# Choosing the experts' tokens in two halves: one during attention's late steps, one beside the gather

### What is the reference?

```python
h = _L0_tok_ref(x, L0_tok_W, L0_tok_b)                 # patches @ W + b
h = h + _L0_attn_ref(_layernorm(h, axis=-1), ...)      # 16 heads of 16, causal
h = h + _L0_ffn_ref(_layernorm(h, axis=-1), ...)
return h

def _L0_ffn_ref(X, Wr, Wqkv, Wo):
    k = min(max(T // SPARSITY, 2), T)                  # 49 // 8 = 6
    logits = jax.nn.sigmoid(jnp.einsum('bth,eh->bte', X, Wr))
    topk_vals, topk_I = jax.lax.top_k(logits.transpose(0, 2, 1), k)
    idx_flat = topk_I.reshape(B, E * k)
    Xg = jnp.take_along_axis(X, idx_flat[:, :, None], axis=1).reshape(B, E, k, H)
    QKV = jnp.einsum('beki,eij->bekj', Xg, Wqkv)
    ...  # rope by topk_I, attention among the 6 chosen tokens, times topk_vals, Wo
    return out.at[jnp.arange(B)[:, None], idx_flat].add(Xpre.reshape(B, E * k, H))
```

### What does the change do?

The operations of the choice become methods of a class `Selection`, of which there are two, one for 16 pairs each. The first half is chosen inside attention: the logits of pairs 0 to 15 are transposed in step 21, and the choice runs a few operations per step on VectorE and GpSimd from step 27 on, up to two parts of `chosen` in steps 32 and 33. The choice now orders -(1 + exp(-logit)) in place of the gate itself. The second half is chosen at the head of the routing block, while TensorE gathers quads 0 and 1. The gather has three sets of two banks, the angles have a bank of their own and leave through ScalarE in place of VectorE, and the loops over quads are written out. The last pair's normalised rows are made by VectorE in place of GpSimd; one of two `keep_clock_up` calls at attention's end and all but the last in the routing block are gone. Buffers of attention are shared with the later stages.

```diff
+class Selection:
...
+    def top(self, eng, k):
+        return eng.max(self.best[:, k * 8:(k + 1) * 8], self.rows[:, k * T:(k + 1) * T])
...
+    def rank_ties(self, eng, k):
+        return eng.tensor_tensor_scan(self.rank[:, k * T:(k + 1) * T], self.ties[:, k * T:(k + 1) * T], self.zeros,
+                                      0.0, ALU.add, ALU.add)
...
+class Shared:
...
+    def choose(self, eng, consts, part):
+        n = PAIRS * E // 4
+        return eng.tensor_tensor(view(self.patch_cols, 0, TOK, part * n * PS, [[PS, n], [1, PS]]),
+                                 view(self.code_cols, 0, TOK, part * n, [[1, n], [0, PS]]),
+                                 view(consts, 0, TOK, C_SLOT, [[0, n], [1, PS]]), ALU.is_equal)
...
 # build_attention, TensorE
+            def turn_logits():
+                wait(pe, act_lg, HALF)
+                wait(pe, dve_attn, FIRST_HALF - 2)
+                nc.tensor.transpose(row_bank, logits[0:TOK, 0:P], ident_tok).then_inc(pe_rows, 1)
...
+                if t == FIRST_HALF - 1:
+                    turn_logits()
                 if exists(t - 1, PAIRS):
                     inverse_sums(t - 1)
                     attend(t - 1)
-                if PAIRS < t < PAIRS + 3:
+                if t == CHOSEN:
+                    turn_codes()
+                if t == PAIRS + 1:
                     keep_clock_up(nc, consts, p_s, 4)
...
 # build_attention, VectorE, at the head of step t
+                if t == CHOSEN - 5:
+                    wait(dve, pool_neg, 1)
+                    for k in range(IMGS):
+                        pick.top(nc.vector, k).then_inc(dve_top, 1)
+                if t == CHOSEN - 4:
+                    wait(dve, dve_top, IMGS)
+                    pick.above_cut(nc.vector).then_inc(dve_cut, 1)
+                    pick.at_cut(nc.vector).then_inc(dve_cut, 1)
+                if t == CHOSEN - 3:
+                    wait(dve, dve_cut, 2)
+                    pick.count(nc.vector).then_inc(dve_count, 1)
+                    wait(dve, pool_zero, 1)
+                    for k in range(IMGS):
+                        pick.rank_ties(nc.vector, k).then_inc(dve_rank, 1)
+                if t == CHOSEN - 2:
+                    wait(dve, dve_rank, IMGS)
+                    wait(dve, pool_room, 1)
+                    pick.fitting(nc.vector).then_inc(dve_fit, 1)
+                if t == CHOSEN - 1:
+                    wait(dve, pool_taken, 2)
+                    for k in range(IMGS):
+                        pick.order_taken(nc.vector, k).then_inc(dve_order, 1)
...
+                    if u == PAIRS - 1:
+                        wait(dve, pool_rstd2, PAIRS)
+                        nc.vector.tensor_scalar(xn2_all[0:TOK, u * D:(u + 1) * D], h_all[0:TOK, u * D:(u + 1) * D],
+                                                moments2[0:TOK, 0:1], rstd2[0:TOK, 0:1], ALU.subtract, ALU.mult
+                                                ).then_inc(dve_xn2, 1)
...
+                if t == CHOSEN:
+                    wait(dve, act_codes, 1)
+                    shared.choose(nc.vector, consts, 0).then_inc(dve_chosen, 1)
+                if t == CHOSEN + 1:
+                    shared.choose(nc.vector, consts, 1).then_inc(dve_chosen, 1)
...
 # build_routing, TensorE
-            keep_clock_up(nc, consts, banks[0][0], 12)
-            pe.wait_ge(r_gate, 1)
...
-            keep_clock_up(nc, consts, banks[0][0], 20)
-            pe.wait_ge(r_code, 1)
...
-            keep_clock_up(nc, consts, banks[0][0], 6)
             def gather(q):
-                pe.wait_ge(r_chosen, q // (NQ // PARTS) + 1)
-                wait(pe, g_dve, (q - 1) * (DC + 1))
+                wait(pe, r_chosen, max(0, q // (NQ // 4) - 1))
+                wait(pe, a_angle, q)
+                nc.tensor.matmul(p_angle[:, 0:QC], consts[0:TOK, C_ROT:C_ROT + P],
+                                 chosen[0:TOK, q * QC:(q + 1) * QC], start=True, stop=True).then_inc(g_angle, 1)
+                wait(pe, g_dve, (q - 2) * DC)
...
+            nc.tensor.transpose(p_turn[:, 0:TOK], logits[0:TOK, P:2 * P], ident[0:TOK, 0:TOK]).then_inc(r_rowsT, 1)
+            gather(0)
+            gather(1)
+            pe.wait_ge(r_code, 1)
+            nc.tensor.transpose(p_turn[0:TOK, P:2 * P], pick.code, ident).then_inc(r_codeT, 1)
+            for q in range(2, NQ):
                 gather(q)
-            keep_clock_up(nc, consts, p_rows, 8)
+            keep_clock_up(nc, consts, p_turn, 8)
...
 # build_routing, VectorE: the second half's choice, then
+            pick.codes(nc.vector).then_inc(r_code, 1)
+            low_rows(0)
+            low_rows(1)
+            dve.wait_ge(r_cols, 1)
+            shared.choose(nc.vector, consts, 2).then_inc(r_chosen, 1)
+            low_rows(2)
+            shared.choose(nc.vector, consts, 3).then_inc(r_chosen, 1)
+            dve.wait_ge(r_exps, 1)
             nc.vector.tensor_scalar(gates[0:TOK, :], gates[0:TOK, :], 1.0, None, ALU.add).then_inc(r_one, 1)
+            low_rows(3)
             dve.wait_ge(r_one, 1)
             nc.vector.reciprocal(gates[0:TOK, :], gates[0:TOK, :]).then_inc(r_gate, 1)
+            for q in range(4, NQ):
+                low_rows(q)
```

More of the change, by code:

```diff
@@ L151, in last_tile, with __init__, sets, every @@
     return next(e for e in range(TILES) if tile_rows(e)[0] <= row < tile_rows(e)[1])
-def build_attention(nc, io, h_all, xn2_all, logits, consts):
+class Selection:
+    def __init__(self, tile, h):
+        def sets(n):
+            return tile[:, h * 686 + n * TOK:h * 686 + (n + 1) * TOK]
+        self.exps, self.rows, self.ties, self.rank, self.taken, self.order, self.code = (
+            sets(n) for n in range(7))
+        self.above = self.code
+        small = 2 * 686 + h * 20
+        self.best = tile[:, small:small + 16]
+        self.room = tile[:, small + 16:small + 18]
+        self.zeros = tile[:, 2 * 686 + 40:2 * 686 + 40 + T]
+    def every(self, block):
+        return view(block, 0, P, 0, [[T, IMGS], [1, T]])
+    def cut(self):
+        return view(self.best, 0, P, SLOTS - 1, [[8, IMGS], [0, T]])
+    def negated(self, eng):
+        return eng.tensor_scalar(self.rows, self.exps, -1.0, -1.0, ALU.mult, ALU.add)
+    def top(self, eng, k):
+        return eng.max(self.best[:, k * 8:(k + 1) * 8], self.rows[:, k * T:(k + 1) * T])
+    def above_cut(self, eng):
+        return eng.tensor_tensor(self.every(self.above), self.every(self.rows), self.cut(), ALU.is_gt)
+    def at_cut(self, eng):
+        return eng.tensor_tensor(self.every(self.ties), self.every(self.rows), self.cut(), ALU.is_equal)
+    def count(self, eng):
+        return eng.tensor_reduce(self.room, self.every(self.above), AX, ALU.add)
+    def rank_ties(self, eng, k):
+        return eng.tensor_tensor_scan(self.rank[:, k * T:(k + 1) * T], self.ties[:, k * T:(k + 1) * T], self.zeros,
+                                      0.0, ALU.add, ALU.add)
+    def room_left(self, eng):
+        return eng.tensor_scalar(self.room, self.room, -1.0, float(SLOTS), ALU.mult, ALU.add)
+    def fitting(self, eng):
+        return eng.tensor_tensor(self.every(self.taken), self.every(self.rank),
+                                 view(self.room, 0, P, 0, [[1, IMGS], [0, T]]), ALU.is_le)
+    def fitting_ties(self, eng):
+        return eng.tensor_tensor(self.taken, self.taken, self.ties, ALU.mult)
+    def all_taken(self, eng):
+        return eng.tensor_tensor(self.taken, self.taken, self.above, ALU.add)
+    def order_taken(self, eng, k):
+        return eng.tensor_tensor_scan(self.order[:, k * T:(k + 1) * T], self.taken[:, k * T:(k + 1) * T], self.zeros,
+                                      0.0, ALU.add, ALU.add)
+    def codes(self, eng):
+        return eng.tensor_tensor(self.code, self.order, self.taken, ALU.mult)
@@ new lines, with __init__ @@
+class Shared:
+    def __init__(self, nc, ctx):
+        self.patch_cols = ctx.enter_context(nc.sbuf_tensor("patch_cols", [P, 4 * KC * P], F32R))
+        self.raw_cols = ctx.enter_context(nc.sbuf_tensor("raw_cols", [P, 2 * KC * P], F32))
+        self.row_tiles = ctx.enter_context(nc.sbuf_tensor("row_tiles", [P, 3 * D], F32))
+        self.chosen = self.patch_cols[:, :].bitcast(F32)
+        self.picks = [Selection(self.raw_cols, h) for h in range(2)]
+        self.code_cols = self.row_tiles[:, 0:PAIRS * E]
+        self.gates = self.row_tiles[:, D:D + PAIRS * E]
+    def choose(self, eng, consts, part):
[3 more added lines that the diff above has]
+                                 view(consts, 0, TOK, C_SLOT, [[0, n], [1, PS]]), ALU.is_equal)
@@ L156, in build_attention @@
+def build_attention(nc, io, h_all, xn2_all, shared, logits, consts):
     with ExitStack() as ctx:
@@ L175, in build_attention @@
         mask_cols = sb("mask_cols", SC, BF16)
-        patches = [sb(f"patches{j}", KC * P) for j in range(2)]
-        patch_parts = [parts(f"patch{j}", KC * P) for j in range(2)]
-        h_tile = [sb(f"h_tile{j}", D) for j in range(3)]
```

(160 more changed lines are left out.)

54 lines of the change are left out of this document (18 added, 36 removed).

### What does the profiler show before the change?

How to read it: one execution, slowest core, us unless ns; L and a number is a source line. 1 busy time by engine, 2 the same in 40 slices (tenths; PEclk the granted TensorE clock), 3 DMA queues, 4 the chain that set the end, 5 groups by cost and what they waited for, 6 DMA issues and landing times. The chain is left out here.

```text
span 427.5 us, 12193 instructions
## 1 busy us (share of the span) xinstructions
PE 390.8 (91%) x4556; PEld 338.5 (79%) x4556; DVE 314.4 (74%) x729; ACT 204.9 (48%) x525; POOL 261.2 (61%) x235
## 2 busy tenths in 40 slices
PE   5968997899999999999899898997999889999896
PEld 2958896788888898798798677776988788987674
DVE  2566868888888888888888887894486576767364
ACT  3447265355454544544545444552113447665553
POOL 8797586888889888788785746645032364541000
PEclk9799999999999999999999999999799999999999
DMA  8751330021022112111000000000300312200044
GB/s 224 267 147 49 95 104 9 21 78 53 5 84 60 55 51 65 39 50 51 15 14 9 4 2 2 3 3 2 100 0 2 98 38 78 71 15 1 2 150 152
DMA packets 13779, 24.20 MB, mean 57 GB/s; under 512 B 1483, under 2 KB 9355, under 8 KB 13723
## 3 DMA queue, kind: packets, MB, share of 16 engines
q1 hardware_dynamic: 13723, 23.43, 18.1%
HBM read 17.00 MB, written 3.21 MB: 47 GB/s over the span
## 5 line engine op out<-in xcount | busy, mean ns | idle before, releaser
L637 ACT COPY probsT<-p_pT 128x392 f32<-128x392 f32 x64 | 28.0, 489 | 72.2 <-PE p_pT L385 72.2
L841 POOL TENSOR_TENSOR patch_lo<-patches,patch_hi 128x768 fp32r<-128x768 f32 x19 | 36.0, 1899 | 14.9 <-ACT patch_hi L577 14.9
L913 POOL TENSOR_TENSOR small<-small 98x1 f32<-98x1 f32 x32 | 18.1, 564 | 41.4 <-DVE small L813 41.4
L916 POOL TENSOR_SCALAR xn_all<-h_all,small 98x256 f32<-98x256 f32 x32 | 39.3, 1227 | 3.3
L766 DVE TENSOR_REDUCE row_max<-p_s 128x16 f32<-128x784 f32 x32 | 31.1, 972 | 12.8 <-PE p_s L365 12.8
L385 PE MATMUL p_pT<-consts,probs 128*128 128x128 f32 x256 | 34.9, 279 | 3.0 <-issue 3.0
L385 PEld LDWEIGHTS p_pT<-consts,probs 128*128 128x128 f32 x256 | 27.4, 141 | 12.5 <-issue 12.4
L646 ACT ACTIVATE probs<-scores 128x392 f32<-128x392 f32 x64 | 30.9, 532 | 9.4 <-DVE scores L771 9.4
L870 POOL TENSOR_SCALAR xn<-h_tile,small 128x256 f32<-128x256 f32 x26 | 32.4, 1246 | 2.7
L771 DVE TENSOR_TENSOR scores<-p_s,row_max 128x392 f32<-128x392 f32 x64 | 33.2, 561 | 1.1
L394 PE MATMUL p_mix<-w_proj,attnT 128*98 128x256 f32 x128 | 33.0, 380 | 0.5 <-DVE attnT L831 0.5
(11 more groups left out here) (205 smaller groups left out, 1113.9 us busy)
## 6 DMA issues: line engine op xcount, KB each, us to landing
patches<-in_patchesT SPq DMA_DIRECT2D x22, 384.0 KB, 3.7
out_rows<-final SPq DMA_DIRECT2D x8, 392.0 KB
w_e<-in_L_ffn_Wqkv SPq DMA_DIRECT2D x8, 384.0 KB, 3.3
k_blocks<-in_patchesT SPq DMA_DIRECT2D x4, 384.0 KB, 8.6
h_all<-h_tile SPq DMA_DIRECT2D x13, 98.0 KB
wo_e<-in_L_ffn_Wo SPq DMA_DIRECT2D x8, 128.0 KB, 2.6
k_blocks<-in_L_tok_W SPq DMA_DIRECT2D x2, 384.0 KB, 5.6
k_blocks<-in_L_attn_w_qkv SPq DMA_DIRECT2D x1, 768.0 KB, 11.1
```

The source lines that it names most:

```text
L841: nc.gpsimd.tensor_tensor(patch_parts[u % 2][1][:], raw_patches(u), patch_parts[u % 2][0][:].bitcast(F32), ALU.subtract).then_inc(pool_plo, 1)
L916: nc.gpsimd.tensor_scalar(xn2_all[0:TOK, u * D:(u + 1) * D], h_all[0:TOK, u * D:(u + 1) * D], moments2[0:TOK, 0:1], rstd2[0:TOK, 0:1], ALU ...
```

### How fast was the old version?

| | us |
|---|---|
| median of 3 runs (lowest, highest) | 429.74 (427.86, 430.13) |
| the profiled execution, its own time | 429.36 |
| its span in the trace | 427.5 |
| TensorE busy (matmuls) | 390.8 (91%) |
| VectorE busy | 314.4 (74%) |
| ScalarE busy | 204.9 (48%) |
| GpSimd busy | 261.2 (61%) |

### Did it help?

New time over old: 1.0148, so slower.

The changed kernel is slower: 434.86 us median (433.61 to 436.18, 4 runs) against 428.97 us (427.86 to 430.13, 4 runs, one more than in the table before). The ratio is 1.0148, 95% interval 1.0097 to 1.0199. The profiled execution took 436.18 us, its span is 434.4 us, and its mean granted clock 0.944; before it was 0.984 in a span of 427.5 us.

A forecast was written before the change was run, and what follows sets the result against it. The prediction took a serial stretch, VectorE choosing tokens after attention, as the bound. It summed 12.3 + 1.5 - 0.3 - 2.5 - 0.5 = 10.5 us gained, from 429.7 to about 419.3 us, range 417 to 423.5 us.

The forecast's parts named there:

- the wait: Between attention's end and the first gather: VectorE alone chooses tokens while TensorE turns identities; removing this gains 12.3 us.
- the shorter tail: At attention's end: most of GpSimd's 1.22 us normalisation and 1.80 us of identity matmuls go, gaining 1.5 us together.
- a third pair of banks: In the eight gathers: TensorE runs 19.6 us without a gap and the same matmuls stay, so no speed-up.
- the second half's codes fit beside two gathers: Head of the routing block: 4.7 us of VectorE steps beside 4.9 us of gathers; waiting for them costs about 0.3 us.
- the inserted operations: In attention's late steps: 0.2 to 0.6 us per step mostly fits VectorE's 0.37 us idle, costing 0.5 us.
- the charge for the clock: At the first gathers: they stand in the low-clock time identities filled, at 205 ns a matmul against 122, costing 2.5 us.
- The contrary case that was named: In all gathers: TensorE meets them cold and the low clock holds, 33 us, total 430.1 us, no gain.

### Why was the prediction wrong?

Main cause. The kernel before spent 12.3 us in which VectorE chose tokens and TensorE multiplied identity matrices. Its clock, too, had fallen at attention's end (at 298.8 us), and rose again among the identities, at 305.6 us, before any gather. The change took the wait away and the identities with it, so that the gather came right behind a tail of short waits at whose end TensorE's clock fell from 2.4 to 1.2 GHz; and the gather's matmuls did not bring it back. The granted clock was 0.50 through all eight gathers, which took 37.7 us in place of 19.6: +18.15 us, and 1.27 us more until the experts begin, against 14.05 us that the earlier start gained. With 14 identity matmuls put ahead of the first gather the kernel took 421.0 us; with one call of four put back into attention's tail it took 415.1 us (ratio to the kernel before 0.9706, interval 0.9631 to 0.9780). With nothing taken from the kernel before but the 38 identity matmuls of its routing block, it took 446.65 us. The clock is the loss, the whole of it and more.

Point by point:

- That the choice stands alone on the path and can be taken off it was right. The prediction set 12.3 us for the wait and 1.5 us for the shorter tail, 13.8 us; measured from VectorE's last operation on the attention result (`attnT`) to the first gather, it was 14.05 us.
- That the gathers are TensorE's own work and cannot gain from a third pair of banks was right: 19.5 us with the new banks and a clock of 1.0, 19.6 us with the old.
- That the second half's codes fit beside two gathers was right: they are ready at 305.05 us, while the first gather is still running, and with the gathers at the full clock (the call of four put back) at 303.99 us, 1.1 us before the second gather ends. The 0.3 us charged for waiting came to nothing.
- That the inserted operations mostly fit into VectorE's idle 0.37 us per late step, with 0.5 us left over, was right. The step with a count and two scans shows it: VectorE finds no idle time left (the maximum follows at once, at 278.05), one with a single comparison leaves 0.20 us. Against the kernel before, the five steps grew by 0.51 us in all (25.09 against 24.58 us).

```profile
277.57 0.24 DVE L188 TENSOR_REDUCE raw_cols<-raw_cols 128x2 f32<-128x98 f32 x1
277.73 0.40 DVE L191 TENSOR_TENSOR_SCAN raw_cols<-raw_cols 128x49 f32<-128x49 f32 x2
278.05 0.95 DVE L902 TENSOR_REDUCE row_max<-p_s 128x16 f32<-128x784 f32 x1
...
282.74 0.97 DVE L902 TENSOR_REDUCE row_max<-p_s 128x16 f32<-128x784 f32 x1 [0.20 <-PE p_s L455]
```

- The step that failed is the charge for the clock, 2.5 us; the low clock cost the gathers 18.15 us. The charge took the low stretch of the kernel before, 5.6 us, as a time that passes whatever TensorE does, and let the first gathers stand in it. But that stretch ended because identities of 128 by 128 ran in it: with those left out, the clock stayed at 0.50 until the gathers began and through all 37.7 us of them. With 14 matmuls of the gather's shape (98 rows, 96 columns) in the place where 14 identities raised the clock, it was at 0.50 when the gathers began, and the kernel took 440.71 us. The kernel before could not show this: its gathers all ran at 1.0, and that they ran on at a high clock says nothing on whether they make one. The end of the stretch, from the trace of the kernel before (columns: stretch, us, busy us by engine, granted clock, DMA share, GB/s):

```profile
304.00:305.00 1.00, 1.00 (x7) 1.00 (x7) 0.00 (x0) 0.00 (x0) 0.00 (x0) 0.50 1.05 371
305.00:306.00 1.00, 1.00 (x8) 1.00 (x8) 0.00 (x0) 0.00 (x0) 0.00 (x0) 0.68 0.81 291
```

- The contrary case that was named, the low clock through all gathers, is the one that came. It was priced at 13.4 us, which made 430.1 us, no change; a time within half a per cent of before was given 4 chances in 100, and a slower kernel, which came, 2. The price was 18.15 us. The ratio of 205 to 122 ns was taken over a row of 24 identity instructions near whose end the clock had already risen; one gather's sixteen instructions show it undiluted, 3.57 us against 1.92.
- The removed call of four matmuls at attention's end was booked as part of the 1.5 us gained in the tail. Put back, it cost the tail 0.14 us and gave some 19 us: it fills a wait, and the next thing behind that wait needs the clock.

The Trainium skill, TensorE: Matmul & The Clock Gate, section "What's actually happening", says that "the default state is throttled, and activity releases the throttle". That the clock stands at one of two levels and follows what the engine did agrees with the windows here, 1.00 and 0.50. That activity by itself releases it does not follow: 37.56 us of matmuls, in which the profile counts TensorE busy for 37.56 us, left it at 0.50.

### What carries over to other kernels?

Before a change takes filler matmuls or a long wait out from in front of a stage, look at the granted clock at the moment when that stage would then begin, and at whether a trace shows the stage's own matmuls raising it: a stage seen only at the high clock says nothing about how it fares from the low one. Full TensorE in the profile is no proof: the gather's matmuls (98 rows by 96 columns) ran at a high clock for 19.6 us in one kernel and at the low one for 37.7 us in another, without a break in either. Here it was cheaper to hold the clock through the tail ahead (a short wait and four identity matmuls, 415.1 us) than to win it back (14 identity matmuls, 421.0 us).

### What did the runs show of the hardware that was not expected?

- Gathers of matmuls of 98 rows by 96 columns, one behind the other, ran at a clock of 1.0 for 19.6 us in the kernel before and at 0.50 for 37.7 us in the kernel after. They do not hold a high clock in every case: with 14 of this shape put ahead of the first gather, the clock was 1.0 when they began at 300.93 us and fell at about 302.8 us, with TensorE busy all the while.
- The fall stands now in a wait, now behind it: at 300.5 us in the kernel after, as the last of its short waits begins; at 298.8 us in the kernel before, 0.4 us behind its wait of 1.75 us; and 2.0 us behind the last wait in the run with 14 matmuls of the gather's shape.
- Small differences in the tail decide some 20 us: with a wait of 0.91 us and four identity matmuls behind it the mean granted clock was 0.989 to 1.0 in all 6 executions seen; with a wait of 2.39 us and the same four it was 0.936 to 0.944 in all 4, and with 0.92 us and without the four 0.944 to 0.952 in the changed kernel's 4.
- The kernel before shows the same in small: of seven executions in one set the shortest took 424.6 us at a mean granted clock of 0.999 and the longest 429.9 us at 0.982.
- GpSimd's power on 98 values took 1.20 us in the one place where it stood beside a VectorE comparison over 768 columns, with the last rows back on GpSimd, and 0.56 us in the same place of the kernel before.
